# A gated cross-attention block on one core: scores of the next batch between the value products, with work moved between VectorE, GpSimd and the DMA queues

## The chip, the core and the metric

One core of a Trainium2 chip. Its engines run their own instruction lists and meet at semaphores: TensorE multiplies, VectorE and ScalarE work on tiles in SBUF and PSUM, GpSimd on tiles in SBUF, SyncE only issues DMAs here. The metric is the time of one execution in microseconds, lower is better; one measurement of before gave 370.9 us with a profile, three gave a median of 368.85 (368.6 to 373.1).

## The reference

For 16 batches of 256 queries, 1601 keys, width 128, in float32:

```python
x = x + jnp.tanh(g_xattn[0]) * _L0_xattn_ref(_layernorm(x, axis=-1), ctx_1024, ctx_1024, ...)
x = x + jnp.tanh(g_ffn[0]) * _L0_ffn_ref(_layernorm(x, axis=-1), ...)
# attention
q = _layernorm(query, ln1_w, ln1_b); k = _layernorm(key, ln2_w, ln2_b); v = _layernorm(value, ln3_w, ln3_b)
probs = jax.nn.softmax(jnp.einsum('bqd,bkd->bqk', q, k) / inv_scale_factor, axis=2)
return _layernorm(jnp.einsum('bqk,bkd->bqd', probs, v), ln4_w, ln4_b)
# ffn: xr and xk mix x with x of the row before
r = sigmoid(xr @ W_r.T); k_act = square(relu(xk @ W_k.T)); out = r * (k_act @ W_v.T)
```

## The kernel before

A batch has 13 key tiles of 128 (the last has 65 rows). `raw` holds the context by rows, `ct` its transpose, both loaded with 832 KB each. `statistics` (L777) takes two tiles per bn_stats on VectorE; `combine` (L337 to L356) makes 1/sqrt of the variances with a power on GpSimd. That vector is written to DRAM and read back to all partitions (`write_line` L267, `read_rows` L273, SyncE), and `normalise_keys` (L788, VectorE) multiplies `ct` by it in two parts of 6 and 7 tiles. TensorE makes `scores` (L425) in seven PSUM banks, two tiles each. ScalarE copies bank 0 (`begin_tops`), VectorE takes maxima over the banks (`maximum` L801), joins them (L807, L813), TensorE transposes them, `split_maximum` reduces and splits them, and after another transpose `shift_scores` (L448) subtracts the maximum in PSUM. `exponentials` (L643, ScalarE) write `probs`; `pv` (L473) multiplies them with `raw`, in two halves t of 128 queries that share one PSUM bank, so half 0 of a batch waits until VectorE has read half 1 of the batch before (`read_values` L843 and L844, semaphore u_done). Then come on VectorE the norm of o, the residual (`add_residual` L874), the statistics of x1, the shift (L888), with the roots on GpSimd (`root`, L388 and L390). ScalarE makes y (`normalise_x1`), TensorE transposes it, ScalarE copies it (`copy_y`), VectorE mixes with the row before (`mix` L898), TensorE multiplies (L513, L516), ScalarE makes the gate, TensorE the value (L527), VectorE `gated_value` (L904) and the sum `final` (L911), and SyncE stores.

Each engine's list is written out by hand in a function `iteration(b)`: its steps are for batch b, `nxt` (b + 1), `prev` (b - 1), `old` (b - 2) and `new` (b + 2). Rounds go from -2 to 17; those from 2 to 13 run in a hardware loop of four rounds. An engine does its list in order, so a step that waits holds up all behind it.

## Time and profile before

| | |
|---|---|
| median of three runs | 368.85 us |
| profiled execution | 370.93 us, span 369.1 us |
| mean granted TensorE clock | 0.948 of 2.4 GHz |
| TensorE busy | 279.5 us (76%) |
| VectorE busy | 262.6 us (71%) |
| ScalarE busy | 188.3 us (51%) |
| GpSimd busy | 129.4 us (35%) |
| DMA | 48.2 MB, mean 131 GB/s |

Busy time is the sum of an engine's instructions. Times of rows count from the start of the span. PE is TensorE, DVE VectorE, ACT ScalarE, POOL GpSimd, SPq the queue of SyncE. An idle time in brackets is what the engine stood ahead of the row, with what ended it. Instructions of one engine overlap a little, since one drains while the next begins.

### The profile page before, as it was taken

The page shows a single profiled execution, that of the slowest core. Times are in us where ns is not written, and L with a number is a line of the kernel's source. Part 1 is how long each engine was busy: PE and PEld are TensorE (multiplying, and loading weights), DVE is VectorE, ACT ScalarE, POOL GpSimd, SP SyncE. Part 2 cuts the span into 40 slices and gives each one's busy share as a digit, 9 for nine tenths or more (in the row PEclk, how much of TensorE's full clock was granted, in tenths as well). Part 3 has the DMA queues.
Part 4 walks back from the last instruction along what each step waited for, and adds up shares of the span by engine and source line. Part 5 has one row for each costly group of instructions (what it writes and reads, how often), then busy time and mean ns, then how long its engine had stood idle before and what let it go on. Part 6 is the DMA issues. An engine that isn't in the chain of part 4 may idle for free.

```text
span 369.1 us, 6370 instructions
## 1 busy us (share of the span) xinstructions
PE 279.5 (76%) x1712; PEld 234.2 (63%) x1712; DVE 262.6 (71%) x630; ACT 188.3 (51%) x499; POOL 129.4 (35%) x203
## 2 busy tenths in 40 slices
PE   0012889888889797989897979888888889899633
PEld 0012668777777676777776868777777777777522
DVE  0164566879797979797888887788878796875241
ACT  0030161656565656556565745474656565756413
POOL 1041441352526171717070716244343526212010
PEclk9999969999999999989999998999999989999665
DMA  7937618261717171727272634536372703000000
GB/s 227 164 113 214 207 47 265 78 204 46 249 61 242 61 241 72 228 92 226 94 226 95 204 117 118 202 102 218 83 237 64 244 13 81 29 15 2 14 5 24
DMA packets 47554, 48.22 MB, mean 131 GB/s; under 512 B 5297, under 2 KB 43441, under 8 KB 47537
## 3 DMA queue, kind: packets, MB, share of 16 engines
q10 hardware_dynamic: 29184, 27.27, 23.5%
q1 hardware_dynamic: 18352, 20.76, 18.9%
q8 instruction: 7, 0.11, 0.1%
q14 instruction: 11, 0.08, 0.1%
HBM read 45.81 MB, written 2.20 MB: 130 GB/s over the span
## 4 chain that ended last, share of the span: by engine, by line
PE 61%; issue 13%; DVE 13%; ACT 8%; DMA 2%; POOL 2%; ACTq 1%; DVEq 0%; POOLq 0%
PE n_ps L473 23%; PE s_ps L425 22%; PE s_ps L408 6%; ACT probs L643 5%; DVE tops L801 4%; PE n_ps L516 3%; PE s_ps L448 3%; DVE mixed_r L898 2%; DVE joined L807 2%; DVE joined L813 2%; PE n_ps L485 2%; PE s_ps L527 1%; DMA rstd_rows<-rstd_line 1%; POOL rstd L353 1%; PE n_ps L513 1%
## 5 line engine op out<-in xcount | busy, mean ns | idle before, releaser
L473 PE MATMUL n_ps<-raw,probs 128*128 128x130 f32 (+1 forms) x832 | 127.6, 295 | 21.8 <-ACT probs L643 20.4
L473 PEld LDWEIGHTS n_ps<-raw,probs 128*128 128x128 f32 (+1 forms) x832 | 114.3, 203 | 35.7 <-ACT probs L643 27.9
L425 PE MATMUL s_ps<-q,keys_t 128*128 128x256 f32 x416 | 105.4, 389 | 6.5 <-DVE keys_t L788 6.2
L425 PEld LDWEIGHTS s_ps<-q,keys_t 128*128 128x128 f32 x416 | 75.5, 196 | 15.1 <-issue 6.5
L388 POOL TENSOR_SCALAR ve<-st 128x2 f32<-128x2 f32 x32 | 23.1, 721 | 174.9 <-DVE st L860 152.7
L643 ACT ACTIVATE probs<-s_ps,log_rstd 128x256 f32<-128x256 f32 x208 | 79.0, 488 | 9.4 <-PE s_ps L448 9.4
L801 DVE TENSOR_TENSOR tops<-tops,s_ps 128x512 f32<-128x512 f32 x80 | 54.7, 684 | 36.3 <-PE s_ps L425 35.9
L788 DVE TENSOR_TENSOR keys_t<-ct,rstd_rows 128x768 f32<-128x768 f32 (+1 forms) x32 | 51.8, 1620 | 8.4 <-DMA rstd_rows<-rstd_line 8.4
L777 DVE BATCH_NORM_STATS2 stats<-raw 128x6 f32<-128x256 f32 x112 | 42.0, 415 | 0.1
L353 POOL TENSOR_TENSOR rstd<-spread,minus_half 128x13 f32<-128x13 f32 x16 | 38.7, 2418 | 0.0
L485 PE MATMUL n_ps<-q_matrix,xt 128*128 128x129 f32 x64 | 10.3, 286 | 20.4 <-DVEq L751 20.4
L670 ACT ACTIVATE k_relu<-n_ps 128x256 f32<-128x256 f32 x16 | 6.1, 383 | 35.6 <-PE n_ps L516 35.6
L485 PEld LDWEIGHTS n_ps<-q_matrix,xt 128*128 128x128 f32 x64 | 10.0, 200 | 21.2 <-issue 20.4
L390 POOL TENSOR_TENSOR r<-ve,minus_half 128x2 f32<-128x2 f32 x32 | 22.4, 701 | 2.7
L602 ACT ACTIVATE tops<-s_ps 128x512 f32<-128x512 f32 x16 | 9.6, 597 | 25.1 <-PE s_ps L425 17.0
L651 ACT ACTIVATE y<-x,shift,r 128x128 f32<-128x128 f32 x32 | 13.9, 483 | 10.0 <-DVE shift L888 9.9
L626 ACT ACTIVATE s_ps<-zeros 128x256 f32<-128x256 f32 x16 | 6.2, 387 | 25.1 <-DVE top L820 25.1
L337 POOL TENSOR_SCALAR spread<-stats 128x13 f32<-128x13 f32 x16 | 5.7, 356 | 36.0 <-issue 21.4
L516 PEld LDWEIGHTS n_ps<-w_t,mixed_r 128*128 128x128 f32 x64 | 9.5, 208 | 13.5 <-DVE mixed_r L898 13.1
L516 PE MATMUL n_ps<-w_t,mixed_r 128*128 128x128 f32 x64 | 12.1, 316 | 7.5 <-DVE mixed_r L898 7.5
L611 ACT ACTIVATE zq<-n_ps,rstd 128x129 f32<-128x129 f32 x32 | 10.0, 366 | 11.3 <-PE n_ps L485 11.3
L513 PE MATMUL n_ps<-mixed_k,w_t 128*128 128x256 f32 x32 | 12.0, 460 | 4.9 <-DVE mixed_k L898 4.6
(84 smaller groups left out, 340.7 us busy)
## 6 DMA issues: line engine op xcount, KB each, us to landing
raw<-in_ctx ACTq DMA_DIRECT2D x16, 832.0 KB, 5.7
ct<-in_ctx_t ACTq DMA_DIRECT2D x16, 832.0 KB, 5.2
rstd_rows<-rstd_line SPq DMA_DIRECT2D x16, 832.0 KB, 4.3
xq<-in_x SPq DMA_DIRECT2D x16, 128.0 KB, 3.8
xt<-in_x_t SPq DMA_DIRECT2D x16, 128.0 KB, 4.0
out_x<-result SPq DMA_DIRECT2D x16, 128.0 KB, 3.4
rstd_line<-rstd SPq DMA_DIRECT2D x16, 6.5 KB, 1.8
bc<-in_w SPq DMA_DIRECT2D x2, 64.0 KB, 8.3
```

The costliest lines, as they stand in the source:

```text
L353: nc.gpsimd.tensor_tensor(rstd[p][:, 0:KT], spread[:, 0:KT], minus_half[:, :].broadcast_to([P, KT]), ALU.pow).then_inc(combined, 1)
L388: nc.gpsimd.tensor_scalar(ve[:, :], of_tiles(st[:, :], SQUARES), 1.0 / D, EPS, ALU.mult, ALU.add).then_inc(eps_added, 1)
L390: nc.gpsimd.tensor_tensor(r[:, :], ve[:, :], minus_half[:, :].broadcast_to([P, QT]), ALU.pow).then_inc(ln_rstd, 1)
L408: return nc.tensor.matmul(out, in_, ident[:, :], is_transpose=True, start=start, stop=True, skip_group_check=True)
L425: nc.tensor.matmul(scores_at(i), keys_t[p][:, i * P:(i + 1) * P], q[p][:, :], start=i % 2 == 0, stop=True, skip_group_check=True).then_inc ...
L473: last = nc.tensor.matmul(u_ps, probs[c.parity][0:r, i, t * P:(t + 1) * P], raw[c.place][0:r, i, :], start=n == 0, stop=n == KT - 1, skip_ ...
L485: last = nc.tensor.matmul(n_ps[:, t * DQ:(t + 1) * DQ], xt[c.parity][:, t * P:(t + 1) * P], q_matrix[:, :], start=True, stop=True, skip_gr ...
L516: last = nc.tensor.matmul(n_ps[:, SQ + t * P:SQ + (t + 1) * P], mixed_r[:, t * P:(t + 1) * P], w_t[:, 0, :], start=True, stop=True, skip_g ...
L643: nc.scalar.activation(probs[p][:, i, :], scores_at(i), ACT.Exp, bias=log_rstd[p][:, i:i + 1]).then_inc(exp_done, 1)
L777: last = nc.vector.bn_stats(stats[p][:, j, :], both.rearrange("p h d -> p d h"))
L788: nc.vector.tensor_tensor(keys_t[p][:, :].rearrange("d (t p) -> d p t", t=KT)[:, :, tiles], ct[p][:, :].rearrange("d (p t) -> d p t", t=KT ...
L801: nc.vector.tensor_tensor(tops[:, :], tops[:, :], s_ps[bank][:, :], ALU.max).then_inc(top_steps, 1)
```

## The change

- TensorE: the first four scores of the next batch go between the value products of half 0, which all end in the same round; the transposed queries go ahead of them. In the last batch half 1 runs beside half 0 in a second bank.
- 1/sqrt of the key variances: ScalarE makes a first value with a logarithm and an exponential (`roots`), GpSimd refines it with one Newton step (`newton`), VectorE turns it in blocks of 32 (`turn_rstd`), and it is written and read in runs of 32. `ctx_t` is laid out to match. The root for the queries has steps of its own.
- The key product has parts of 8 and 5 tiles; the first stands right behind `split_maximum` and ahead of the read-out of half 1. Three statistics move behind the shift of x1.
- `mix` and `final` move from VectorE to GpSimd; `copy_y` writes both scaled copies.
- SyncE issues all loads of a batch, raw three batches ahead. ScalarE issues four loads of constants (before: 19 small ones by SyncE).
- Batch 0 gets its keys from `raw`, scaled and transposed on TensorE, without DRAM. TensorE runs 44 products with nobody waiting for them at the start.
- The loop covers rounds 2 to 9.

```diff
-KEY_PARTS = ((0, 6), (6, KT))
+EARLY = 4
+FIRST_KEYS = 8
+KEY_PARTS = ((0, FIRST_KEYS), (FIRST_KEYS, KT))
...
+CLOCK_UP = 44
...
-    first, last = LAG, B - AHEAD
+    first, last = LAG, 10
...
+            return s_ps[0][:, 0:DV] if c.known and c.n == B - 1 and t == 1 else n_ps[:, 0:DV]
...
+        def line_order(vector, tiles):
+            return vector.rearrange("p (g t j) -> p g t j", g=GROUPS, j=BLOCK)[:, :, tiles, :]
+        def tile_order(vector, tiles):
+            return vector.rearrange("p (t g j) -> p g t j", g=GROUPS, j=BLOCK)[:, :, tiles, :]
...
-                sp.wait_ge(combined, c.upto(COMBINED, K_RSTD))
-                sp.dma_start(rstd_line[p].rearrange("(p t) -> p t", t=KT), rstd[p][:, 0:KT]).then_inc(line_out[p], 16)
+                sp.wait_ge(rstd_turned, c.upto(1, 1))
+                sp.dma_start(rstd_line[p], rstd_t[:, :]).then_inc(line_out[p], 16)
             def read_rows(c):
...
                 sp.wait_ge(line_out[p], c.loads(16))
...
             def iteration(b):
                 nxt, new, old = b.shift(1), b.shift(2), b.shift(-2)
...
+                if b.known and b.n == -AHEAD:
+                    load_first_raw()
                 do(load_queries, new)
...
-                    load_constants()
-                do(write_line, nxt)
-                do(read_rows, nxt)
+                if nxt.known and nxt.n == 0:
...
+                else:
+                    do(write_line, nxt)
+                    do(read_rows, nxt)
+                if not (new.known and new.n == 0):
+                    do(load_keys, new)
+                do(load_raw, b.shift(RAW_AHEAD))
                 do(store, old)
...
+            def newton(c):
...
+                pool.wait_ge(stats_done, c.upto(1, 1))
...
+                nc.gpsimd.tensor_scalar(half_var[:, :], of_tiles(st, SQUARES)[:, 0:KT], -0.5 / D, -0.5 * EPS, ALU.mult,
+                                        ALU.add).then_inc(combined, 1)
...
+                pool.wait_ge(roots_done, c.upto(1, 1))
+                nc.gpsimd.tensor_tensor(newton_a[:, :], half_var[:, :], first_rstd[:, :], ALU.mult).then_inc(combined, 1)
...
+                nc.gpsimd.tensor_tensor(newton_b[:, :], newton_a[:, :], first_rstd[:, :], ALU.mult).then_inc(combined, 1)
...
+                nc.gpsimd.tensor_scalar(newton_a[:, :], newton_b[:, :], 1.0, 1.5, ALU.mult, ALU.add).then_inc(combined, 1)
...
+                nc.gpsimd.tensor_tensor(rstd[p][:, 0:KT], newton_a[:, :], first_rstd[:, :], ALU.mult).then_inc(combined, 1)
+            def value_columns(c):
...
+                                        ALU.add)
+                nc.gpsimd.tensor_scalar(log_rstd[p][:, :], log_var[:, :], -0.5, 0.0, ALU.mult, ALU.add)
+                nc.gpsimd.tensor_tensor(raw[c.place][:, :, D], half_var[:, :], rstd[p][:, 0:KT],
+                                        ALU.mult).then_inc(combined, 1)
...
+            def mix(c, which):
+                pool.wait_ge(y_evac, c.upto(2, which + 1))
...
+                to, rest, part = ((mixed_k, rest_k, part_k), (mixed_r, rest_r, part_r))[which]
+                nc.gpsimd.tensor_tensor(to[:, :], rest[:, 0:SQ], part[:, :], ALU.add).then_inc(mixed, 1)
+            def final(c):
+                pool.wait_ge(gated_done, c.upto(1, 1))
...
+                nc.gpsimd.tensor_tensor(result[c.parity][:, :, :], gated[:, :, :], x1[c.parity][:, :, :],
+                                        ALU.add).then_inc(result_done, 1)
...
             def iteration(b):
-                nxt, prev = b.shift(1), b.shift(-1)
-                do(combine, nxt)
+                nxt, prev, old, new = b.shift(1), b.shift(-1), b.shift(-2), b.shift(2)
+                do(newton, nxt)
+                do(mix, old, 0)
+                do(mix, old, 1)
+                do(value_columns, nxt)
+                do(query_bias, nxt)
                 do(residual_with_bias, prev)
-                do(query_bias, nxt)
+                do(query_roots, new)
                 do(root, prev, 0)
                 do(root, prev, 1)
+                do(final, old)
...
+            def keep_clock_up():
+                for _ in range(CLOCK_UP):
+                    nc.tensor.matmul(n_ps[:, 0:P], ident[:, :], ident[:, :], start=True, stop=True, skip_group_check=True)
+            def transpose_first_keys():
+                for n, (lo, hi) in enumerate(KEY_PARTS):
...
+                    for i in range(lo, hi):
+                        last = transpose(s_ps[2 + i // 4][:, (i % 4) * P:(i % 4 + 1) * P], probs[1][:, i, 0:D], i % 4 == 0)
...
+                ends = b.known and b.n == B - 1
+                if b.known and b.n == -AHEAD:
+                    keep_clock_up()
+                for i in range(EARLY, 6):
                     do(scores, b, i)
                 do(transpose_y, old)
-                for i in range(6, 8):
-                    do(scores, b, i)
+                do(scores, b, 6)
                 do(queries, nxt)
-                for i in range(8, 10):
+                for i in range(7, 10):
                     do(scores, b, i)
                 do(receptance_and_key, old)
                 for i in range(10, KT):
                     do(scores, b, i)
...
                 for n in range(BANKS):
                     do(shift_scores, b, n)
...
-                    do(pv, b, 0, n)
                 do(transpose_queries, nxt)
-                for n in range(4, 8):
+                if nxt.known and nxt.n == 0:
+                    transpose_first_keys()
+                for n in range(0, 3):
                     do(pv, b, 0, n)
                 do(value, old)
-                for n in range(8, 11):
+                for i in range(EARLY):
+                    do(scores, nxt, i)
+                    for n in range(3 + 2 * i, 5 + 2 * i):
+                        do(pv, b, 0, n)
+                        if ends:
+                            pv(b, 1, n - 3)
+                for n in range(3 + 2 * EARLY, KT):
                     do(pv, b, 0, n)
+                    if ends:
+                        pv(b, 1, n - 3)
+                if ends:
+                    for n in range(KT - 3, KT):
+                        pv(b, 1, n)
...
+            def roots(c):
...
+                act.wait_ge(stats_done, c.upto(1, 1))
...
+                else:
...
+                nc.scalar.activation(log_var[:, :], of_tiles(st, SQUARES)[:, 0:KT], ACT.Ln, bias=eps[:, :],
...
+                nc.scalar.activation(first_rstd[:, :], log_var[:, :], ACT.Exp, scale=-0.5).then_inc(roots_done, 1)
...
+                for rest, part, mu, other in ((rest_k, part_k, MUK, REST_K), (rest_r, part_r, MUR, REST_R)):
+                    nc.scalar.activation(rest[:, 1:1 + SQ], half_ps, ACT.Copy, scale=column(other))
+                    nc.scalar.activation(part[:, :], half_ps, ACT.Copy, scale=column(mu)).then_inc(y_evac, 1)
...
-                do(load_raw, new)
-                do(load_keys, new)
...
+                if b.known and b.n == -AHEAD:
+                    load_constants()
                     gates()
-                do(begin_tops, b)
-                do(normalise_x1, old)
-                do(logarithms, b)
                 do(copy_y, old)
                 do(queries, nxt)
                 do(gate_and_relu, old)
                 do(zero_half, b)
                 do(copy_top_rows, b)
-                for n in range(0, 6):
+                for n in range(0, 3):
                     do(exponentials, b, n)
                 do(copy_queries, nxt)
-                for n in range(6, KT):
+                for n in range(3, KT):
                     do(exponentials, b, n)
+                do(normalise_x1, prev)
+                if nxt.known and nxt.n == 0:
+                    copy_first_keys()
+                do(begin_tops, nxt)
+                do(roots, new)
...
+            def statistics_x(c):
+                dve.wait_ge(xq_in[c.place], c.loads_of_four(16))
...
+                nc.vector.bn_stats(stats[c.parity][:, PAIRS - 1, :],
+                                   xq[c.place][:, :, :].rearrange("p h d -> p d h")).then_inc(x_stats_done, 1)
+            def scale_first_keys(n):
...
+                dve.wait_ge(combined, K_RSTD)
+                nc.vector.tensor_tensor(probs[1][:, tiles, 0:D], raw[0][:, tiles, 0:D],
+                                        rstd[0][:, tiles].unsqueeze(2).broadcast_to([P, tiles.stop - tiles.start, D]),
+                                        ALU.mult).then_inc(keys_scaled, 1)
+            def turn_rstd(c):
+                dve.wait_ge(combined, c.upto(COMBINED, K_RSTD))
...
+                nc.vector.transpose(rstd_t[:, :], rstd[c.parity][:, :]).then_inc(rstd_turned, 1)
...
-                nc.vector.tensor_tensor(keys_t[p][:, :].rearrange("d (t p) -> d p t", t=KT)[:, :, tiles],
-                                        ct[p][:, :].rearrange("d (p t) -> d p t", t=KT)[:, :, tiles],
-                                        rstd_rows[:, :].rearrange("d (p t) -> d p t", t=KT)[:, :, tiles],
+                nc.vector.tensor_tensor(tile_order(keys_t[p][:, :], tiles), line_order(ct[p][:, :], tiles),
+                                        line_order(rstd_rows[:, :, :].rearrange("p g r -> p (g r)"), tiles),
                                         ALU.mult).then_inc(keys_done, 1)
...
                 if b.known and b.n == -AHEAD:
                     query_constants()
-                if b.known and b.n == 0:
                     gate_constants()
+                do(read_values, prev, 0)
                 do(maximum, b, 1)
-                do(read_values, prev, 0)
                 do(maximum, b, 2)
+                if nxt.known and nxt.n == 0:
+                    scale_first_keys(0)
+                    scale_first_keys(1)
+                    dve.sem_inc(rstd_turned, 1)
+                else:
+                    do(turn_rstd, nxt)
                 do(maximum, b, 3)
-                do(mix, old, 0)
                 do(maximum, b, 4)
-                do(mix, old, 1)
+                do(statistics_x, new)
                 do(statistics, new, range(0, 2))
                 do(maximum, b, 5)
                 do(join_maxima, b)
...
                 do(statistics, new, range(2, 3))
                 do(split_maximum, b)
-                do(statistics, new, range(3, 6))
-                do(normalise_keys, nxt, 0)
+                if not (nxt.known and nxt.n == 0):
+                    do(normalise_keys, nxt, 0)
                 do(read_values, prev, 1)
...
-                do(statistics, new, range(6, PAIRS))
+                do(statistics, new, range(3, 4))
                 do(add_residual, prev)
                 do(statistics_x1, prev)
-                do(normalise_keys, nxt, 1)
+                if not (nxt.known and nxt.n == 0):
+                    do(normalise_keys, nxt, 1)
                 do(shift_x1, prev)
+                do(statistics, new, range(4, PAIRS - 1))
                 do(gated_value, old)
-                do(final, old)
...
```

VectorE, the middle of a round, from the split of the maximum to the next round's first maxima (keys_t are the keys times 1/sqrt, stats<-raw the statistics of the batch after next, o the read-out). Before:

```order
L833 TENSOR_TENSOR top_cols<-top,top_cols 128x8
L777 BN_STATS stats<-raw 128x6 x3
L784 ISA
L788 TENSOR_TENSOR keys_t<-ct,rstd_rows 128x128x6
L842 REGISTER_ALU
L843 RECIPROCAL inv_sums<-n_ps 128x1
L844 SCALAR_TENSOR_TENSOR o<-n_ps,w_bc 128x128
```

Now:

```order
L985 TENSOR_TENSOR top_cols<-top,top_cols 128x8
L937 ISA
L941 TENSOR_TENSOR keys_t<-ct,rstd_rows 128x4x8x32
L996 RECIPROCAL inv_sums<-n_ps 128x1
L997 SCALAR_TENSOR_TENSOR o<-n_ps,w_half 128x128
```

The three statistics are gone from here and the product ahead of the read-out has 8 tiles instead of 6. GpSimd, from the last root of a round to the first steps of the next (st of the norms, half_var and newton of the key variances). Before:

```order
L390 TENSOR_TENSOR r<-ve,minus_half 128x2
L333 REGISTER_ALU
L335 REGISTER_ALU
L337 TENSOR_SCALAR spread<-stats 128x13
L339 TENSOR_SCALAR spread<-stats 128x2
L341 TENSOR_SCALAR raw<-stats 128x13
L343 REGISTER_ALU
L346 ISA
L351 TENSOR_TENSOR rstd<-spread,minus_half 128x2
L353 TENSOR_TENSOR rstd<-spread,minus_half 128x13
```

Now:

```order
L475 TENSOR_TENSOR r<-ve,minus_half 128x2
L440 ISA
L441 TENSOR_TENSOR result<-gated,x 128x256
L381 REGISTER_ALU
L383 TENSOR_SCALAR half_var<-stats 128x13
L385 REGISTER_ALU
L387 TENSOR_TENSOR newton_a<-half_var,first_rstd 128x13
L388 REGISTER_ALU
L389 TENSOR_TENSOR newton_b<-newton_a,first_rstd 128x13
L390 REGISTER_ALU
L394 TENSOR_SCALAR newton_a<-newton_b 128x13
L395 REGISTER_ALU
```

The sum of the output (result) now stands between the roots and the Newton steps, and the two additions of mix follow those.

## Rows read from the trace of the kernel before

**Rows 1.** Busy time by stretch: us of PE, PEld, DVE, ACT, POOL; clock; DMA
```profile
66.24:335.42 269.18, 233.03 (x1490) 196.03 (x1490) 220.46 (x516) 161.53 (x432) 108.05 (x161) 0.98 0.43 135
```
**Rows 2.** Timeline, one period, TensorE and ScalarE: start, us, what, idle before
```profile
111.44 1.89 PE L425 MATMUL s_ps<-q,keys_t 128*128 128x256 f32 x8
...
117.12 0.71 PE L516 MATMUL n_ps<-w_t,mixed_r 128*128 128x128 f32 x4 [0.54 <-DVE mixed_r L898]
...
120.48 0.44 PE L408 MATMUL s_ps<-ident,joined 128*128 128x128 f32 x2 [0.45 <-DVE joined L813]
120.76 1.51 PE L473 MATMUL n_ps<-raw,probs 128*128 128x130 f32 x12
...
123.20 0.73 PE L448 MATMUL s_ps<-top_rows,minus_ones 2*128 2x256 f32 x7
124.99 1.16 PE L473 MATMUL n_ps<-raw,probs 65*128 65x130 f32 x8 [1.05 <-ACT probs L643]
...
127.37 0.86 PE L473 MATMUL n_ps<-raw,probs 128*128 128x130 f32 x4 [0.56 <-ACT probs L643]
...
123.62 2.29 ACT L643 ACTIVATE probs<-s_ps,log_rstd 128x256 f32<-128x256 f32 x6 [0.60 <-PE s_ps L448]
```
**Rows 3.** Timeline, the same period, VectorE
```profile
118.83 0.69 DVE L801 TENSOR_TENSOR tops<-tops,s_ps 128x512 f32<-128x512 f32 x1 [1.10 <-PE s_ps L425]
...
123.01 1.50 DVE L788 TENSOR_TENSOR keys_t<-ct,rstd_rows 128x768 f32<-128x768 f32 x1
...
124.41 0.35 DVE L844 SCALAR_TENSOR_TENSOR o<-n_ps,w_bc 128x128 f32<-128x128 f32 x1
...
127.93 0.43 DVE L882 BATCH_NORM_STATS2 st<-x 128x6 f32<-128x256 f32 x1
```
**Rows 4.** Timeline, the same period, GpSimd
```profile
109.52 1.36 POOL L388 TENSOR_SCALAR ve<-st 128x2 f32<-128x2 f32 x1 [1.39 <-DVE st L882]
...
111.65 0.21 POOL L337 TENSOR_SCALAR spread<-stats 128x13 f32<-128x13 f32 x1
...
115.99 0.73 POOL L373 TENSOR_TENSOR xb<-xq,b_bc 128x256 f32<-128x256 f32 x1
...
126.18 0.22 POOL L388 TENSOR_SCALAR ve<-st 128x2 f32<-128x2 f32 x1 [8.94 <-DVE st L860]
```
**Rows 5.** SyncE's DMA issues of that period; landing times by tile, us
```profile
115.77 0.34 SPq L267 DMA_DIRECT2D rstd_line<-rstd  x1
117.62 0.33 SPq L273 DMA_DIRECT2D rstd_rows<-rstd_line  x1
...
raw<-in_ctx ACTq DMA_DIRECT2D x16, 832.0 KB, 5.7
...
rstd_rows<-rstd_line SPq DMA_DIRECT2D x16, 832.0 KB, 4.3
...
DMA to landing us min/median/max: 2.2/3.8/6.9
```
(The last line is that of xq.)

**Rows 6.** Groups by line and shape: busy us, mean ns of one
```profile
L801 DVE TENSOR_TENSOR tops<-tops,s_ps 128x512 f32<-128x512 f32 x80 | 54.7, 684 | 36.3 <-PE s_ps L425 35.9
...
L788 DVE TENSOR_TENSOR keys_t<-ct,rstd_rows 128x896 f32<-128x896 f32 x16 | 27.8, 1738 | 0.0
L788 DVE TENSOR_TENSOR keys_t<-ct,rstd_rows 128x768 f32<-128x768 f32 x16 | 24.0, 1501 | 8.4 <-DMA rstd_rows<-rstd_line 8.4
```
**Rows 7.** The start: first 10 us as a stretch, VectorE's and TensorE's timeline
```profile
0.00:10.00 10.00, 0.00 (x0) 0.00 (x0) 0.00 (x0) 0.00 (x0) 1.28 (x11) 1.00 0.74 227
...
16.94 0.16 DVE L716 RECIPROCAL cols<-cols 128x1 f32<-128x1 f32 x1 [16.94 <-DMA bc<-in_b]
...
20.38 2.39 DVE L777 BATCH_NORM_STATS2 stats<-raw 128x6 f32<-128x256 f32 x7
...
34.84 6.69 PE L425 MATMUL s_ps<-q,keys_t 128*128 128x256 f32 x16 [6.16 <-DVE keys_t L788]
```
**Rows 8.** The end: VectorE's timeline, second read-out of the last batch
```profile
352.54 0.17 DVE L843 RECIPROCAL inv_sums<-n_ps 128x1 f32<-128x1 f32 x1 [7.71 <-PE n_ps L473]
```

## Prediction and its working

> **What bounds the kernel now.** I read the stretches first. From the shift of batch 1 to the shift of batch 15 the kernel spends 269.2 us on 14 batches, 19.2 us each; ahead of that lie 66.2 us, behind it 33.7 us [rows 1]. In the middle TensorE is busy 233 us and VectorE 220 of 269, so neither is a full bound: the period is a ring of waits. The timeline of one period shows which. TensorE stands 0.54 us for mixed_r, 0.45 for the joined maxima, 1.05 ahead of the first value product and 0.56 once the copy of the queries has pushed the exponentials back [rows 2]: 2.6 us, so TensorE's own work is 19.05 - 2.6 = 16.4 us. The 1.05 us is put down to the exponentials, but the first of these was long done: the value product also waits for the read-out of the previous batch (u_done), and that stood on VectorE behind a 1.50 us key product from 123.01 and ended at 124.76 [rows 3], 0.23 us before TensorE went on.
>
> **The change, in the steady period.** Four scores of the next batch now stand between the value products. After the shift TensorE has a pair of transposes (0.44), 13 value products at 0.22 (six in 1.51 with the drain of the last), the FFN's value product (0.45, as two of these) and four scores at 0.43 (four in 1.89), together 5.5 us of work, against 13 exponentials at 0.38 (six in 2.29), 5.0 us [rows 2]. So the 0.56 goes and most of the 1.05. Taking them out gives a TensorE-only period of about 16.1 us. I then looked for a ring longer than that. Let G be the end of the gated product on VectorE (last of its round), R the start of the second read-out.
>
> *From R to G.* In the trace R is 124.35 (the row has its second instruction), statistics of x1 end at 128.36, R + 4.0, and the second key product follows at once. The variance step on GpSimd takes 0.22 us at 126.18 but 1.36 at 109.52, beside that product [rows 3, 4], so I let it end with the product; the root (about 0.7, as the xb row) and the shift follow. The product now has 5 tiles. If it takes 0.84 us (below): R + 4.75, root 5.5, shift 5.65, then the three statistics that were moved behind the residual chain (3 x 0.33), gated about 0.45 (its 256 columns at the rate of the maxima, and its start): G = R + 7.05.
>
> *From G to the next shift.* The final addition moved from VectorE to GpSimd (128x256 there: 0.73, row xb) and stands ahead of the Newton steps of the next round: 0.1 + 0.73. The power over 13 columns is gone; instead come five 128x13 steps of 0.21, for which I take 0.3 each with the gap [rows 4]: 1.5, done at G + 2.3. Then the two additions of mix, 1.5 us, at G + 3.85. The receptance product starts at G + 3.9. From its start to the fifth maximum was 1.71 (117.12 to 118.83), to the transposed maxima 1.65 (to 120.48), to the shift 2.7 to 2.8 [rows 2, 3]. So the shift comes at G + 10.05, R 0.1 later, and the period is 10.15 + 7.05 = **17.2 us**.
>
> *The other ring*: rstd is turned on VectorE at G + 2.5, written and broadcast by DMA. Write issue to read issue was 117.62 - 115.77 = 1.85, rows landing 4.3 [rows 5]: G + 8.7. The first key product, now 8 tiles and ahead of the read-out, takes 1.3: G + 10.0. That is just under 10.15, so the order "keys ahead of read-out" costs nothing only by 0.1 us. VectorE from G to the fifth maximum has 0.45 + 4 x 0.65 + 0.15 + 3 x 0.35 = 4.3 us against 5.6: not a bound. ScalarE gets one copy of 0.47 and two small roots and loses two DMA issues; it was busy 161.5 of 269.2 [rows 1]. The second gating wait is new: the transposed y of a batch waits for the gated product, G + 0.05, where TensorE has just done its scores.
>
> *The key product's price* is not in the trace in its new form. Now 6 tiles take 1501 ns and 7 take 1738: 237 ns per 128 columns, 1.85 ns a column, with a write step of one tile (512 bytes) between neighbouring elements. A maximum of 512 columns takes 684 ns, at most 1.34 a column with its fixed part, about 1.18 without it [rows 6]. The new layout writes and reads runs of 32. Upper bound: as now, 1.97 us for 8 tiles and 1.26 for 5. Lower: as the maximum, 1.29 and 0.84. Reads with a 512 byte step cost the statistics nothing (7 in 2.39 us, 0.33 each [rows 7]), so the step of the write is what sets the old product apart; I take the lower. The Trainium skill (SBUF — State Buffer, section Door 1: The DMA port swizzle) says that SBUF has lines of 16 bytes and each access that goes to a new line pays; by it the old write pays at every element and the new one at every fourth, which leads to the lower bound too, while the statistics' rows speak against it for reads.
>
> The transpose and the DMA of 4 pieces per row (1664 bytes in place of 6656) also lack a row. Transpose: taken as 0.15, between nothing and the 0.35 of the 128 column read-out [rows 3]. Rows: 4.3 as now, at worst the 5.7 that raw takes in pieces of 512 bytes [rows 5].
>
> **The start.** Before: constants at 16.94, first scores 34.84 [rows 7]. Nine small constant loads become two, issued by ScalarE; batch 0 takes its keys from raw by transposes, so the DMA round trip is gone for it. Walk (estimates, by bytes at the rate of the first loads, 227 GB/s [rows 7], plus 2.2 us to land): constants 5.3; query constants 3.44 (16.94 to 20.38) and gate constants 0.9: 9.6; x and eight statistics 2.7: 12.3; roots and Newton 2.0; two scalings 2.1: 16.4; transposes and copies: first scores 18.8. Then statistics of batch 1 to 19.3, its Newton 22.1, turned 22.4, maxima and joining 4.5: 26.9, shift 29.7. TensorE warms up on 44 idle matmuls meanwhile: the first eight scores took 6.69 us, 0.84 each, where 0.43 is the later pace. The next shift follows 15.6 later (rounds 0 and 1 have no FFN): 45.3 in place of 66.2, **-20.9**.
>
> **The end.** The last batch's two halves of value products are interleaved into two banks; before, the second half ran alone and its read-out came at 352.54, 17.1 after the shift [rows 8]. Now at about 26 x 0.22 + 0.45 + 0.3 = 6.9. From there the chain to the end was 369.1 - 352.5 = 16.6, that is 23.5. I add 1.8, an estimate: y of batch 15 now stands on ScalarE behind the gates of batch 14, which the earlier read-out overtakes. 25.3 in place of 33.7, **-8.4**.
>
> **Sum.** Middle: 14 x 17.2 = 240.8, less 0.7 in the first, plus 1.5 for stumbles at loop ends (before: 269.2 - 14 x 19.05 = 2.5): 241.6, **-27.6**. Total -56.9 against the profiled run's 370.9: 314. Its span is 369.1 and 1.8 lies around it; the median run was 2.1 shorter. I say **313**.
>
> **Rivals.**
> - *The key product stays slow* (1.85 a column). G = R + 7.5, R = G + 8.8 + 1.9: 18.2 us, 14 more: 327. For: its form is unmeasured. Chance 0.15.
> - *A load is late.* xq is issued behind the store, at G + 1.4; at best it lands 2.2 later, but 3.8 is its median [rows 5]. Its statistics now stand ahead of the fifth maximum: at 3.8 that comes 0.75 later, 17.95. Rows 1 us late give about the same. 323. Chance 0.12.
> - *GpSimd is held up* or TensorE's clock dips. The Trainium skill (SBUF — State Buffer, section Who interferes with whom) says a GpSimd instruction that reads SBUF waits out a VectorE instruction with two SBUF inputs; rows 4 agree (1.36 for 0.22), and this change puts three more additions there. By my order they run beside maxima, with one input in SBUF. If one meets the joining (256 columns, about 0.4) each round: 6 us, 320. Chance 0.08; 0.03 more for a start that is 6 us later.
> - *Quicker*: the steps on GpSimd come sooner than walked, so that TensorE bounds at 16.4 with small stands: 14 x 0.8 less, 302. Chance 0.10.
> - *Slower than before*: one queue now carries all loads; if the rows land after 9 us instead of 4.3, the DMA ring is 2.5 + 1.85 + 9 + 1.3 + 7.05 = 21.7 and the time 376. It decides from there; against it, raw takes 5.7 for the same bytes even in pieces of 512 bytes [rows 5]. Chance 0.02.
>
> The forecast itself has 0.50 (its own range 306 to 320). 2% is about what can be told from no change. All cases but the last are faster by far more: faster 0.96, same 0.02, slower 0.02. The range 301 to 329 leaves out the quicker half of one case and both tails.
>
> **What would show it.** Period 17.2; 8-tile product 1.3 us, 5-tile 0.84; final addition right behind gated, Newton's last step at G + 2.3, receptance product waiting on mixed_r by about 0.3; rows landing just as VectorE is ready; shifts of batches 0 and 1 at 30 and 45; 25 us from the last shift. Wrong if VectorE waits on DMA before statistics of xq, or if the ring runs through something I hold idle (ScalarE's begin of tops, behind y).

## The result, and the profile after

The changed kernel takes 348.68 us (median of four, 346.69 to 351.65); before took 368.99 in the same comparison. The ratio is 0.943, 95% interval 0.933 to 0.953. It is faster, as forecast, but the forecast was 313 us with a range up to 329: of 56 us that were to be gained, 20 came. The profiled execution took 347.4, its span is 345.4. A kernel has faster and slower executions, and of those below the traces of b2 and c2 are of slower ones (350.2 and 335.5 us; the fast ones of these kernels take 342.5 to 343.9 and 329.9 to 334.2), the ratios are of fast ones alone.

| | before | predicted | after | one piece (below) |
|---|---|---|---|---|
| up to the shift of batch 1 | 66.2 | 45.3 | 49.6 | 49.5 |
| 14 periods | 269.2 | 241.6 | 269.6 | 244.7 |
| from the last shift on | 33.7 | 25.3 | 26.2 | 26.0 |
| mean granted clock | 0.948 | | 0.931 | 0.964 |

The whole gain lies in the first and the last batch. The middle is as long as before. The stretch from the shift of batch 1 to that of batch 15, with the columns of [rows 1]:

```profile
49.60:319.19 269.59, 234.83 (x1491) 199.05 (x1490) 192.12 (x490) 169.44 (x458) 104.04 (x252) 0.96 0.47 139
```

VectorE is busy 192 us in place of 220, so its work did get less, and nothing became of it. From the page of after, the chain that ended last by engine and by line, then the group of the key products:

```profile
DMA 28%; PE 18%; DVE 18%; issue 14%; POOL 11%; ACT 4%; POOLq 1%; SPq 0%; DVEq 0%; ACTq 0%
DMA rstd_rows<-rstd_line 22%; PE n_ps L563 7%; DMA rstd_line<-rstd_t 7%; PE s_ps L515 5%; DVE keys_t L941 4%; POOL r L475 3%; POOL ve L473 3%; PE s_ps L498 2%; DVE stats L906 2%; DVE o L1004 2%; DVE x L1029 2%; DVE st L1037 2%; DVE st L1013 1%; DVE tops L953 1%; ACT y L774 1%
...
L941 DVE TENSOR_TENSOR keys_t<-ct,rstd_rows 128x1024 f32<-128x1024 f32 (+1 forms) x30 | 30.5, 1016 | 29.3 <-DMA rstd_rows<-rstd_line 29.2
```

The chain now runs through the line's DMAs for 29% of the span. VectorE stood 8.4 us ahead of its first key product before [rows 6]; it now stands 29.2 in 14 rounds, 2.1 on average. By shape the new products take:

```profile
L941 DVE TENSOR_TENSOR keys_t<-ct,rstd_rows 128x1024 f32<-128x1024 f32 x15 | 18.4, 1226 | 29.3 <-DMA rstd_rows<-rstd_line 29.2
L941 DVE TENSOR_TENSOR keys_t<-ct,rstd_rows 128x640 f32<-128x640 f32 x15 | 12.1, 807 | 0.0
```

One period on VectorE, from a gated product to the next read-out (the columns of [rows 3]):

```profile
154.92 0.47 DVE L1051 SCALAR_TENSOR_TENSOR gated<-s_ps,cols,gate 128x256 f32<-128x256 f32 x1
...
158.06 0.21 DVE L932 STREAM_TRANSPOSE rstd_t<-rstd 128x32 f32<-128x32 f32 x1 [1.02 <-POOL rstd L396]
...
161.05 0.69 DVE L953 TENSOR_TENSOR tops<-tops,s_ps 128x512 f32<-128x512 f32 x1 [0.39 <-PE s_ps L515]
...
164.23 0.17 DVE L985 TENSOR_TENSOR top_cols<-top,top_cols 128x8 fp32r<-128x8 f32 x1
166.71 1.23 DVE L941 TENSOR_TENSOR keys_t<-ct,rstd_rows 128x1024 f32<-128x1024 f32 x1 [2.31 <-DMA rstd_rows<-rstd_line]
167.85 0.16 DVE L996 RECIPROCAL inv_sums<-n_ps 128x1 f32<-128x1 f32 x1
```

And GpSimd beside it, from the final addition to the first of mix:

```profile
155.58 0.73 POOL L441 TENSOR_TENSOR result<-gated,x 128x256 f32<-128x256 f32 x1 [1.76 <-DVE gated L1051]
...
157.72 0.21 POOL L396 TENSOR_TENSOR rstd<-newton_a,first_rstd 128x13 f32<-128x13 f32 x1
157.89 0.72 POOL L435 TENSOR_TENSOR mixed_k<-rest_k,part_k 128x256 f32<-128x256 f32 x1
```

SyncE's issues in the same period, and the landing times of the rows by tile (before: median 4.3 [rows 5]):

```profile
156.49 0.41 SPq L332 DMA_DIRECT2D out_x<-result  x1
157.08 0.39 SPq L290 DMA_DIRECT2D xq<-in_x  x1
157.58 0.44 SPq L293 DMA_DIRECT2D xt<-in_x_t  x1
158.30 0.34 SPq L314 DMA_DIRECT2D rstd_line<-rstd_t  x1
160.01 0.38 SPq L321 DMA_DIRECT2D rstd_rows<-rstd_line  x1
160.57 0.37 SPq L307 DMA_DIRECT2D ct<-in_ctx_t  x1
...
DMA to landing us min/median/max: 5.6/6.0/7.6
```

Here G (the end of gated) is 155.39. Newton ends at G + 2.5 (said 2.3), the line is issued at G + 2.9 (2.5), the rows' read at G + 4.6 (4.35), the product starts at G + 11.3, 6.7 us behind the read's issue (said 4.3), and takes 1.14 to the read-out: R = G + 12.5 in place of G + 10.15. From R to the next gated end, 174.97 in the trace, are 7.1 (said 7.05). TensorE, in the same place:

```profile
158.74 0.69 PE L616 MATMUL n_ps<-mixed_k,w_t 128*128 128x256 f32 x2 [0.62 <-POOL mixed_k L435]
...
165.50 0.74 PE L538 MATMUL s_ps<-top_rows,minus_ones 2*128 2x256 f32 x7
166.60 0.44 PE L498 MATMUL s_ps<-ident,zq 128*128 128x128 f32 x2 [0.37 <-ACT probs L766]
168.51 1.64 PE L563 MATMUL n_ps<-raw,probs 65*128 65x130 f32 x6 [1.47 <-ACT probs L766]
```

The shift is where it was forecast (G + 10.1, said 10.05), but the value product behind it waits for the read-out, as in [rows 2], now 1.47 us. The row puts it down to probs; the first exponentials are long done (from 166.07 on), and the read-out ended at 168.27. The six products then take 1.64 us; a round without the stand takes 0.94 for them (188.19 in the trace). As a stretch (busy us of PE, PEld, DVE, ACT, POOL; clock; DMA):

```profile
168.50:171.20 2.70, 2.69 (x11) 2.63 (x12) 2.23 (x8) 2.70 (x8) 0.91 (x2) 0.50 0.76 220
```

The granted clock is 0.50 there, the lower of the two levels (1.2 of 2.4 GHz), behind a stand of 1.47 us. Not every stand is followed by that: behind one of 2.11 us, which the trace does put down to the read-out, the six products take 0.94 at the full clock:

```profile
53.16 0.94 PE L563 MATMUL n_ps<-raw,probs 65*128 65x130 f32 x6 [2.11 <-DVE o L997]
...
53.10:55.50 2.40, 2.34 (x17) 2.24 (x18) 2.00 (x7) 2.15 (x6) 0.94 (x2) 1.00 0.94 275
```

The slow stretch doesn't lengthen the period from 155.39 to 174.97, since R to G is 7.1 as said. But TensorE carries its lateness into the next one. There the receptance product starts at 180.24, G + 5.3 where this period has G + 3.35, the shift comes at G + 11.85, and the key product finds its rows in place and waits for nothing:

```profile
186.82 0.73 PE L538 MATMUL s_ps<-top_rows,minus_ones 2*128 2x256 f32 x7
...
185.86 1.23 DVE L941 TENSOR_TENSOR keys_t<-ct,rstd_rows 128x1024 f32<-128x1024 f32 x1
```

Behind longer stands without a slow stretch (2.12 us at 207.87, 2.47 at 285.66) the receptance product comes at G + 3.9 and G + 3.8, so the slow stretch has a share in it. That one round, 19.2 us, is held by TensorE, as a late effect of the rows; in the others VectorE waits for the rows. Put together from these rows the period with a wait is 2.9 + 1.7 + L + 1.14 + 7.1 = 12.85 + L, with L the landing: 18.9 for the median of 6.0, 19.5 for the 6.7 shown. The mean of 14 is 269.6 / 14 = 19.26. Single periods, from one gated end to the next, go from 17.4 to 20.4.

### The profile page after: what moved, and what is told of

Its sections match the earlier page's. It is cut to its first block, busy times and chain, and to the rows that moved or that the text cites. A ratio compares the mean times of both kernels' runs of the same rounds, so it can differ in the third digit from the quotient of the medians.

```text
span 345.4 us, 6590 instructions
## 1 busy us (share of the span) xinstructions
PE 289.3 (84%) x1813; PEld 246.7 (71%) x1813; DVE 229.3 (66%) x598; ACT 200.2 (58%) x535; POOL 126.4 (37%) x319
## 2 busy tenths in 40 slices
DMA packets 50746, 46.76 MB, mean 135 GB/s; under 512 B 3872, under 2 KB 48544, under 8 KB 50720
## 4 chain that ended last, share of the span: by engine, by line
DMA 28%; PE 18%; DVE 18%; issue 14%; POOL 11%; ACT 4%; POOLq 1%; SPq 0%; DVEq 0%; ACTq 0%
DMA rstd_rows<-rstd_line 22%; PE n_ps L563 7%; DMA rstd_line<-rstd_t 7%; PE s_ps L515 5%; DVE keys_t L941 4%; POOL r L475 3%; POOL ve L473 3%; PE s_ps L498 2%; DVE stats L906 2%; DVE o L1004 2%; DVE x L1029 2%; DVE st L1037 2%; DVE st L1013 1%; DVE tops L953 1%; ACT y L774 1%
## 5 line engine op out<-in xcount | busy, mean ns | idle before, releaser
L563 PE MATMUL n_ps<-raw,probs 65*128 65x130 f32 (+1 forms) x806 | 120.1, 288 | 16.3 <-DVE o L997 9.6
L563 PEld LDWEIGHTS n_ps<-raw,probs 65*128 65x128 f32 (+1 forms) x806 | 113.9, 201 | 25.1 <-issue 10.3
L515 PE MATMUL s_ps<-q,keys_t 128*128 128x256 f32 x416 | 115.3, 395 | 0.0
L473 POOL TENSOR_SCALAR ve<-st 128x2 f32<-128x2 f32 x32 | 11.6, 364 | 136.4 <-DVE st L1013 113.7
L941 DVE TENSOR_TENSOR keys_t<-ct,rstd_rows 128x1024 f32<-128x1024 f32 (+1 forms) x30 | 30.5, 1016 | 29.3 <-DMA rstd_rows<-rstd_line 29.2
L441 POOL TENSOR_TENSOR result<-gated,x 128x256 f32<-128x256 f32 x16 | 11.7, 730 | 26.8 <-DVE gated L1051 26.8
L630 PE MATMUL s_ps<-w_t,k_sq 128*128 128x128 f32 x64 | 13.1, 341 | 2.3 <-ACT k_sq L797 2.3
L1029 DVE SCALAR_TENSOR_TENSOR x<-a,r,xb 128x128 f32<-128x128 f32 x32 | 9.8, 349 | 7.4 <-issue 4.5
L570 PE MATMUL n_ps<-ident 128*128 128x128 f32 x88 | 12.6, 316 | 2.1 <-POOL ident L366 2.1
L435 POOL TENSOR_TENSOR mixed_k<-rest_k,part_k 128x256 f32<-128x256 f32 x16 | 11.6, 727 | 6.9 <-ACT part_k L786 6.6
```

What stands on the lines that cost most here:

```text
L473: nc.gpsimd.tensor_scalar(ve[:, :], of_tiles(st[:, :], SQUARES), 1.0 / D, EPS, ALU.mult, ALU.add).then_inc(eps_added, 1)
L515: nc.tensor.matmul(scores_at(i), keys_t[p][:, i * P:(i + 1) * P], q[p][:, :], start=i % 2 == 0, stop=True, skip_group_check=True).then_inc ...
L563: last = nc.tensor.matmul(u_at(c, t), probs[c.parity][0:r, i, t * P:(t + 1) * P], raw[c.place][0:r, i, :], start=n == 0, stop=n == KT - 1, ...
L941: nc.vector.tensor_tensor(tile_order(keys_t[p][:, :], tiles), line_order(ct[p][:, :], tiles), line_order(rstd_rows[:, :, :].rearrange("p g ...
L1029: last = nc.vector.scalar_tensor_tensor(x1[c.parity][:, t, :], a4[:, t, :], r4[:, t:t + 1], xb[:, t, :], ALU.mult, ALU.add)
```

## Experiments

Theory P: the new layout makes the broadcast a read of four runs of 1664 bytes per partition in place of one of 6656, and that is what lands late. Theory Q: the load of ct, issued 0.56 us behind it on the same queue, shares the DMA engines with it. Theory R: the loss comes through the late rows and the whole chain behind them, so that the place of the key product ahead of the read-out adds little; its rival is that TensorE's stand behind that order is what costs. "Before" in each comparison ran on the same chip at the same time.

**a1: ct behind raw (Q).**
```diff
+                do(load_raw, b.shift(RAW_AHEAD))
                 if not (new.known and new.n == 0):
                     do(load_keys, new)
-                do(load_raw, b.shift(RAW_AHEAD))
                 do(store, old)
```


> The changed kernel with the load of ct issued behind that of raw, some 5 us later than now, so that nothing is issued right behind the broadcast of the rows. Theory Q (the rows share the queue and the DMA engines with the ct load issued 0.5 us behind them): rows land 4.3 to 4.7 us after issue instead of 6.0 in the median, the period falls from 19.3 to about 17.3, time 317 to 325. Theory P (the rows are slow because they now go in four pieces of 1664 bytes per partition): rows still at 6 us, period 19.3, time 345 to 350.

336.63 us, ratio 0.915 (0.907 to 0.923), 12 less than the changed kernel. The rows by their tile, the product's wait (us, times) and the landing:
```profile
  DMA rstd_rows<-rstd_line: 20.0, 15
...
DMA to landing us min/median/max: 5.0/5.5/6.2
```
Between the forecasts: the load behind costs 0.5 us of landing, and 5.5 is still 1.2 more than 4.3. The product's wait falls by 9.2 us (29.2 to 20.0), most of the 12.

**a2: one piece (P).** The write stays; the read takes the first 6656 bytes of the line as one run. It leaves out the step over the gaps of the line, so the keys get factors that aren't theirs; the amount of work is the same.
```diff
-                sp.dma_start(rstd_rows[:, :, :], line.unsqueeze(0).broadcast_to([P, GROUPS, KT * BLOCK])).then_inc(
-                    rows_in[p], 16)
+                line = rstd_line[p].rearrange("r j -> (r j)")[0:KP]
+                sp.dma_start(rstd_rows[:, :, :].rearrange("p g r -> p (g r)"),
+                             line.unsqueeze(0).broadcast_to([P, KP])).then_inc(rows_in[p], 16)
```


> The changed kernel with the broadcast of the rows read as one run of 6656 bytes per partition instead of four of 1664; the ct load stays right behind it. The values in the rows are then not those the keys need, so the scores differ; the work is the same. Theory P: rows land at 4.3 to 4.7 us, period about 17.3, time 317 to 325. Theory Q: rows stay near 6 us, period 19, time 343 to 350.

321.5 us (320.0 to 322.1), ratio 0.870 (0.865 to 0.876): 27 less, with ct where it was. VectorE's timeline in a2, the end of the maximum and the product:
```profile
170.12 0.17 DVE L986 TENSOR_TENSOR top_cols<-top,top_cols 128x8 fp32r<-128x8 f32 x1
170.32 1.23 DVE L942 TENSOR_TENSOR keys_t<-ct,rstd_rows 128x1024 f32<-128x1024 f32 x1
```
The rows by their tile in a2:
```profile
DMA to landing us min/median/max: 4.2/4.4/4.8
```
And the middle of a2 as a stretch:
```profile
49.51:294.20 244.69, 225.45 (x1495) 189.65 (x1497) 190.69 (x491) 169.06 (x458) 103.65 (x252) 1.00 0.47 152
```
Here the product starts right behind the split of the maximum, as the prediction had it; in 8 rounds it still waits, 5.6 us in all. The period is 244.7/14 = 17.5 us (said 17.2), and the granted clock is 1.00. P holds, and with its read in one piece the change does in the middle nearly what was forecast.

**a3: ct issued by ScalarE** (behind the gate's input; the first ones stay on SyncE).
```diff
             def gate_and_relu(c):
...
                 nc.scalar.activation(gate_in[:, :], n_ps[:, SQ:2 * SQ], ACT.Relu, bias=gate_floor[:, :])...
+                do(load_keys, c.shift(4))
```


> The changed kernel with the ct load issued from ScalarE's queue, at nearly the same moment (0.3 to 0.8 us behind the rows). Theory Q in its narrow form (order within one queue): rows land at 4.3 to 4.7 as beside the raw load of the first batch in the kernel before, time 317 to 327. Theory Q in its wide form (the sixteen engines are shared whatever the queue): rows at 6 us or more, time as the changed kernel, 345 to 352. Theory P: 345 to 350 as well.

356.43 us, ratio 0.963 (0.952 to 0.973): 8 more than the changed kernel, and above both forecasts. The rows land in 6.7 (5.8 to 7.6), the product waits 35.2 us in all. ct goes out 0.7 us behind the rows in one round (165.85 against 165.14) and 0.05 us ahead of them in the next (184.84 against 184.89); its issue also takes 0.35 us of ScalarE between the gate's steps. No run separates the two, so the 8 us are open, but another queue gave no cover. The Trainium skill (DMA: Bandwidth & Descriptors, section Issuing engines are not separate DMA queues) says that DMAs run on the same 16 engines and interleave, whoever issues them; this trace agrees, as the rows land no sooner than with both loads on one queue (6.7 against 6.0).

**a4: read-out first (R).**
```diff
-                    do(normalise_keys, nxt, 0)
                 do(read_values, prev, 1)
+                    do(normalise_keys, nxt, 0)
```


> The changed kernel with the read-out of the values ahead of the 8-tile key product again. Theory R (the ring runs through rows, key product and then the read-out with the residual chain): the read-out no longer stands behind the rows, but the rest of the chain does, so the ring through the rows keeps its length less the 0.3 us of the read-out; TensorE's 1.5 us stand ahead of the first value product goes and its clock no longer dips, yet the period falls by only 0.2 to 0.5 us: time 339 to 346. If instead TensorE's stand is what costs: period falls by about 1.5 us, time 322 to 330.

342.05 us, ratio 0.930 (0.923 to 0.937): 6.6 less by the medians, 5 by the ratios, as theory R had it. Rows still land in 6.2 and the product still waits, 8.7 us in all; VectorE's timeline in a4:
```profile
163.43 0.17 DVE L996 RECIPROCAL inv_sums<-n_ps 128x1 f32<-128x1 f32 x1 [1.20 <-PE n_ps L563]
...
164.47 1.22 DVE L941 TENSOR_TENSOR keys_t<-ct,rstd_rows 128x1024 f32<-128x1024 f32 x1 [0.62 <-DMA rstd_rows<-rstd_line]
```
So the order of the two takes about a fifth to a quarter of what the pieces take. With the product first, the late rows hold u_done and TensorE too; with it second, only the chain behind: the six value products start in this round (164.70) without a stand, in 0.94 us.

**b1: a compact line.** Four writes of 13 partitions leave no gaps, and one run with the right values can be read (the read's lines are those of a2).
```diff
-                sp.dma_start(rstd_line[p], rstd_t[:, :]).then_inc(line_out[p], 16)
+                for g in range(GROUPS):
+                    sp.dma_start(rstd_line[p][g * KT:(g + 1) * KT, :], rstd_t[g * BLOCK:g * BLOCK + KT, :])...
```


> The changed kernel with rstd written to DRAM compactly, by four DMAs of 13 partitions instead of one of 128, so that the broadcast reads one run of 6656 bytes with the right values; ct stays right behind it. Theory P (the pieces of 1664 bytes made the rows slow, which the run with one run of 6656 bytes bears out): rows land at 4.4 us instead of 6.0, but the three more issues on SyncE cost about 0.4 us each between the write and the read: period 18.8 to 19.0, time 337 to 343. If the four issues cost nothing: 321.

331.3 us (328.9 to 333.4), ratio 0.897 (0.889 to 0.905), less than the forecast of 337 to 343. Landing 4.3 again. The four writes go out in 1.56 us, and the read follows 2.5 us behind the first:
```profile
151.60 1.56 SPq L315 DMA_DIRECT2D rstd_line<-rstd_t  x4
154.11 0.35 SPq L323 DMA_DIRECT2D rstd_rows<-rstd_line  x1
```
That is 0.8 more than one write takes (1.7), 15 rounds of it are 12 us; against a2 the kernel is 9.8 longer.

**b2: two pieces** of 3328 bytes. As in a2 the read doesn't step over all gaps, so half of the tiles get factors that aren't theirs, with the same work.
```diff
-                line = rstd_line[p].rearrange("(g r) j -> g (r j)", g=GROUPS)[:, 0:KT * BLOCK]
+                line = rstd_line[p].rearrange("(g r) j -> g (r j)", g=2)[:, 0:2 * KT * BLOCK]
...
-                sp.dma_start(rstd_rows[:, :, :], line.unsqueeze(0).broadcast_to([P, GROUPS, KT * BLOCK])).then_inc(
+                sp.dma_start(rstd_rows[:, :, :].rearrange("p (a g) r -> p a (g r)", a=2),
+                             line.unsqueeze(0).broadcast_to([P, 2, 2 * KT * BLOCK])).then_inc(
```


> The changed kernel with the rows read in two pieces of 3328 bytes per partition (the values are then not the right ones for half of the tiles; the work is the same). Theory P as a cost per piece: between 4.4 us (one piece) and 6.0 (four), so about 4.9 to 5.0, time 328 to 333. Theory P as a threshold (any split costs the whole): 6.0 us and 345 to 350.

343.87 us (342.5 to 350.2), ratio 0.929 (0.921 to 0.937), far above the 328 to 333 of a cost per piece and just below the 345 to 350 of a threshold. The rows land in 6.3, as with four pieces. The rows by their tile, and the packets of the whole run from the page of b2:
```profile
DMA to landing us min/median/max: 5.6/6.3/7.1
...
DMA packets 46906, 46.76 MB, mean 134 GB/s; under 512 B 3872, under 2 KB 40864, under 8 KB 46880
```
The changed kernel has 50746, a2 44986. (50746 - 44986) / 15 = 384: a read has 512 packets with four pieces, 256 with two (1920 / 15 = 128 more than a2), 128 with one. The time doesn't follow the count: the first cut costs nearly all. The Trainium skill (DMA: Bandwidth & Descriptors, section Specifications) gives 512 bytes as the least transfer for line rate; 1664 and 3328 are far above that and land 1.6 to 1.9 us later than 6656, so here the measurement decides. Why is open: both reads in pieces also step over gaps in DRAM, the reads of one run don't, and no run has pieces without gaps.

**b3, b4: Newton steps ahead of the final addition** (on a1; b4 with the read-out first too), to have the line out earlier.
```diff
-                do(newton, nxt)
                 do(mix, old, 0)
...
                 do(root, prev, 1)
+                do(newton, new)
                 do(final, old)
```


> The changed kernel with ct issued behind raw (336.6 us by itself) and, on GpSimd, the Newton steps of the batch after next moved ahead of the final addition of the old one, at the end of the round instead of the start of the next. Theory ring (the period is the ring through gated product, final addition, Newton steps, turn, write, rows, keys, residual chain): Newton leaves the shadow of the final addition, 0.8 us less per period and up to 1.5, 14 periods: 320 to 326. Rival (TensorE or the mix additions bound the period once the rows are quicker): 333 to 337, since mix keeps its place.

> As the run with Newton first, and the read-out of the values ahead of the 8-tile key product. If the rows are ready by then, the read-out ahead costs the key product 0.4 us and gains nothing: 320 to 330, within 1% of the run without it. If the rows are still late by 0.7 us or more, the read-out fills the wait: 2 to 6 us less than the run without it.

b3 355.11 us, ratio 0.964 (0.956 to 0.972); b4 349.61, 0.949 (0.941 to 0.957): 18.5 and 13.0 more than a1, where both were forecast to be quicker than it or the same. b4 is 5.5 below b3, as said for rows that are late. SyncE's queue in b3:
```profile
156.33 0.40 SPq L332 DMA_DIRECT2D out_x<-result  x1
156.91 0.39 SPq L290 DMA_DIRECT2D xq<-in_x  x1
157.41 0.43 SPq L293 DMA_DIRECT2D xt<-in_x_t  x1
157.88 0.42 SPq L314 DMA_DIRECT2D rstd_line<-rstd_t  x1
```
VectorE at the same time:
```profile
155.60 0.21 DVE L932 STREAM_TRANSPOSE rstd_t<-rstd 128x32 f32<-128x32 f32 x1 [0.35 <-POOL rstd L396]
...
159.20 0.43 DVE L914 BATCH_NORM_STATS2 stats<-xq 128x6 f32<-128x256 f32 x1 [1.81 <-DMA xq<-in_x]
```
The turn is done at 155.8, but the write goes out at 157.88: SyncE waits with the store for the final addition, which is now later, and the loads of x and the line stand behind the store, issued one after the other from 156.33 on. The statistics of x then wait 1.81 us for their load, ahead of the fifth maximum. That is the rival "a load is late" of the prediction; it did not occur in the changed kernel and did here.

**c1 to c3: queries loaded a batch earlier**, ahead of the store, on b1 (c2: with Newton first; c3: and the read-out first). In the very first round their old place stays.
```diff
-                do(load_queries, new)
...
                 do(load_raw, b.shift(RAW_AHEAD))
+                do(load_queries, b.shift(RAW_AHEAD))
                 do(store, old)
```


> The kernel with the compact line (331.3 us), and SyncE issues x and its transpose for the batch three ahead before it waits for the store of the old result, so that neither stands behind the store. If the compact line's ring is write, rows, keys, residual chain, gated, final, Newton: the loads of x are not on it and the write starts at the turn as before; 0 to 4 us less, 327 to 332. If the statistics of x were what held the fifth maximum: 10 us less, 321.

> The same with the Newton steps ahead of the final addition. With Newton first and the loads of x behind the store the time went up, from 336.6 to 355.1, and VectorE waited 22.7 us for xq. Theory S (it was the loads of x behind a later store): with the loads ahead of the store the wait is gone and Newton's 0.8 us per period are gained: 316 to 324. Rival (Newton first holds up something else, mix or the gates): 335 to 350.

> The same and the read-out of the values ahead of the 8-tile key product. If VectorE still waits for the rows by 0.5 us or more, the read-out fills that wait: 3 to 8 us less than the run without it. If the rows are in time: within 3 us of it.

c1 329.72 us, ratio 0.894 (0.887 to 0.901); c2 334.52, 0.902 (0.892 to 0.911); c3 333.05, 0.906 (0.900 to 0.912). c2 missed its forecast of 316 to 324, and theory S had only part of it: with the loads ahead of the store Newton first costs at most 5 us (c2 against c1), where it cost 18.5 (b3 against a1), but it gains nothing. c3 is within 3 us of c2. SyncE's queue in c2:
```profile
171.98 0.41 SPq L334 DMA_DIRECT2D out_x<-result  x1
172.45 1.66 SPq L315 DMA_DIRECT2D rstd_line<-rstd_t  x4
```
c1 met its own. In c2 the turn started at 171.34, and again the write waits behind the store, to G + 3.2 (G is 169.26), where c1 has it at G + 2.9 (169.50 with G 166.62).

**c4: no warm-up products.**
```diff
-CLOCK_UP = 44
+CLOCK_UP = 0
```


> The changed kernel without the 44 products at its start. If they keep TensorE's clock up for batch 0: the transposes and the first scores run at half speed, first shift 3 to 5 us later than 31.75, time 350 to 354. If the clock would have been granted anyway, or falls in the waits of batch 0 whatever is done: first shift within 1 us, time 345 to 350.

347.13 us (two executions), ratio 0.943 (0.936 to 0.950), as with them. The first 14 scores take 4.28 us in place of 3.37 and the first shift comes at 33.03 instead of 31.75, 1.3 later, between the two forecasts; at the end nothing is left of that.

**d1 to d3: the line ahead of the store.** Write and read of the line of b + 2 now stand at the end of a round, ahead of the store: d1 on c2, d2 on c1, d3 on c2 with one write and four pieces.
```diff
-                    do(write_line, nxt)
-                    do(read_rows, nxt)
...
+                    do(write_line, new)
+                    do(read_rows, new)
                 do(store, old)
```


> The kernel with the compact line, the queries loaded three batches ahead and the Newton steps ahead of the final addition (c2), with one more edit: on SyncE the write and the read of the line stand ahead of the store. In the trace of c2 the turn starts at 171.34, 2.2 us after the gated product ended, but the store (issued at 171.98, it waits for the final addition) stands ahead of the write, which goes out at 172.45, later behind the gated product than in c1. Theory S (SyncE's order kept the gain of the early Newton steps from c2): the write goes out at G + 2.4 instead of G + 2.95, the period falls by 0.5 to 17.5 us, 14 times that is 7 below c1: 320 to 325 us. Rival M (the two additions of mix, now 0.3 us later on GpSimd, or something else holds c2): 330 to 335, as c2.

> As d1, but with the Newton steps behind the final addition as in the changed kernel; against c1 only the place of write and read on SyncE differs. In c1 the store is out at G + 1.05 and the write at G + 2.95, so the store does not hold the write. Theory S: same as c1, 328 to 332 us. Rival M makes no other forecast here; a gain of more than 3 us would mean that the store in front costs something by itself.

> As d1, but with the line written by one DMA and read in four runs of 1664 bytes, as in the changed kernel. Theory P (the cut into pieces is what makes the rows late, whatever stands around it): rows land 5.3 to 6.0 us after their issue, the write-to-read step takes 1.75 instead of 2.5 us; rows at G + 2.4 + 1.75 + 5.6 = 9.75, product 1.15, next G 7.05 later, period 17.95: 328 to 333 us, 5 to 10 more than d1. Rival: with the write out early there is slack and the pieces cost nothing, within 2 us of d1.

d1 327.18 us (325.6 to 330.2), ratio 0.883 (0.877 to 0.890); d2 334.49, 0.901 (0.894 to 0.908); d3 333.63, 0.900 (0.894 to 0.905). SyncE's queue in d1:
```profile
168.71 1.59 SPq L315 DMA_DIRECT2D rstd_line<-rstd_t  x4
171.29 0.34 SPq L323 DMA_DIRECT2D rstd_rows<-rstd_line  x1
171.82 0.42 SPq L334 DMA_DIRECT2D out_x<-result  x1
```
The write goes out at G + 2.3 (G is 166.39), and d1 is 5 to 7 below c2 (ratios 0.883 and 0.902, their intervals just apart): theory S had the place right. It fell short of its 320 to 325. In this trace the shift of batch 2 comes 20.9 us behind that of batch 1, in a2 16.6, and SyncE's read for it stands 4.3 us behind the write where 2.5 is usual; the loads in flight at the start are the likely reason, which no run isolated. d2 was to be equal to c1, 328 to 332; the intervals just overlap, and it is rather slower: where Newton's last step comes behind the final addition, the new place of the line gains nothing. d3 against d1: the four pieces cost 6.4 us even with the line out early, their rows land in 6.2 where d1's take 4.5, as P said. d1 is the version to keep, 12% below before.

## Why the prediction was wrong, point by point

- **"Rows: 4.3 as now, at worst the 5.7 that raw takes in pieces of 512 bytes".** This is the step that failed. The rows take 6.0 in the median and 6.7 in the period shown, above the bound given as the worst. Of the 2.6 us by which the first key product starts later than said (G + 11.3 for 8.7), 2.4 are this landing; the rest is Newton, the turn and the write, 0.4 later, less a write-to-read step that is 0.15 shorter. The sum took a landing time from a row with another shape of transfer and with other traffic around it. a2 puts 27 of the 36 us between forecast and result down to the cut alone.
- **"That is just under 10.15, so the order costs nothing only by 0.1 us".** The prediction saw that the DMA ring closed 0.1 us ahead of the other and still gave late loads, rows or x, 0.12. With a margin of 0.1, any error of the least known term goes straight into the period, 14 times. The rival "rows 1 us late" had the mechanism, at about half the size; "slower than before" had it at twice to three times.
- **The old ring did fall away.** The scores between the value products, the moved statistics and the mix on GpSimd do what was said: R to G 7.1 (7.05), shift at G + 10.1 (10.05), fifth maximum and joining as walked, in the rounds without a slow stretch of TensorE. a2 has 17.5 for 17.2.
- **The key product.** 1.23 and 0.81 us for 1.29 and 0.84: the lower bound. The prediction put the old price down to the step of 512 bytes in the write; the new layout also turns reads in runs of 6 or 7 elements into runs of 32, and no run changes one without the other, so that part is argued. The rival "stays slow" is out.
- **GpSimd.** The additions take 0.73 beside maxima, so no hold-up there. The variance step of x1 (ve) takes 0.55 in place of 1.36 [rows 4] beside the shorter 5-tile product. The Trainium skill (SBUF — State Buffer, section Who interferes with whom), by which such a step waits for a VectorE instruction with two SBUF inputs, agrees with both: it takes what is left of the product. TensorE's clock dips were in the same rival, and do occur behind some of the stands for the read-out.
- **The start: 49.6 for 45.3.** The constants land at 7.64, not at 5.3; the steps behind them keep within 0.4 of the walk up to the first scores (20.70 for 18.8) and the first shift (31.75 for 29.7). The rest, 2.2 us, is batch 1, whose rows VectorE awaits 1.8 us, while TensorE runs at the lower clock from 33.4 to 38.0.

```profile
7.64 0.16 DVE L840 RECIPROCAL cols<-cols 128x1 f32<-128x1 f32 x1 [7.64 <-DMA bc<-in_norms]
```
- **The end: 26.2 for 25.3.** The number held, in part by luck. The terms shown for the read-out, 26 x 0.22 + 0.45 + 0.3, add up to 6.5 and not to 6.9; the last read-out comes 7.8 behind the shift (326.99 against 319.19). From there to the end are 18.4 in place of 16.6, the 1.8 that were added, but not for the reason given: ScalarE is idle for 1.13 us ahead of the last y. GpSimd is what stands in the way, with the mix additions of batch 14 and xb ahead of the variance step, which starts 1.8 us behind its statistics (328.09 to 328.52) where it started 0.2 behind them before.

```profile
326.99 0.17 DVE L996 RECIPROCAL inv_sums<-s_ps 128x1 f32<-128x1 f32 x1 [0.47 <-PE s_ps L563]
...
329.54 0.79 POOL L458 TENSOR_TENSOR xb<-xq,b_bc 128x256 f32<-128x256 f32 x1
330.30 0.19 POOL L473 TENSOR_SCALAR ve<-st 128x2 f32<-128x2 f32 x1
```

In sum the miss of 33 us of span is 28 in the middle, 4.3 at the start and 0.9 at the end; a2, with one edit, brings the middle back to 3 us of its forecast.

## What to carry to other kernels

When a layout is changed to make an engine's instruction cheaper, price the DMA that fills the layout by a row with the same run length and the same neighbours on the queues; the two products here got 1.2 us cheaper a round (3.24 to 2.03), and the transfer 1.7 us dearer. Where two rings are within 0.1 us of each other, the chance of the longer one is the chance that its least known term is mis-sized, not a tail. And where one queue carries store, loads and a hand-over that an engine waits for, put the hand-over ahead of what waits for another engine, if it is ready first: in b3 and c2 the line stood behind such a store, and d1 won 5 to 7 us over c2 by the other order. In d2 the line wasn't ready before the store, and the same order won nothing.

## What the runs showed of the hardware

- A broadcast of 832 KB from one line in DRAM to 128 partitions lands in 4.2 to 4.5 us as one run of 6656 bytes per partition (medians of before, a2, b1, c1 to c3, d1, d2), in 6.3 as two of 3328 (b2), in 5.3 to 6.7 as four of 1664 (b3 5.3, a1 5.5, the changed kernel 6.0, d3 6.2, a3 6.7).
- A load of 832 KB issued 0.56 us behind it costs the read in four pieces 0.5 us (6.0 against a1's 5.5); the read in one piece lands in 4.4 with that load behind it (a2). Issued on another queue it costs no less (a3, 6.7).
- Three more small writes (1.6 KB each, b1) ahead of a read that waits for them cost 0.8 us, not three times a write's 1.7: the issue of all four takes 1.56 us on SyncE, and the read follows 2.5 us behind the first.
- VectorE takes 1226 ns for 1024 columns of the key product with runs of 128 bytes on both sides, 1.20 a column, against 1.85 with a step of 512 bytes between neighbours in the write and runs of 24 or 28 bytes in the reads [rows 6].
- A GpSimd step that takes 0.2 us by itself took 1.36 beside a 1.73 us key product and 0.55 beside one of 0.81; each time it ended within 0.1 us of the product.
- Stands of TensorE of 2.11 us (53.16) and 1.47 us (168.51) were followed by a granted clock of 1.00 and of 0.50.
